# Five low-half subtractions of fc1's weights, from VectorE to GpSimd

### What is the reference?

```python
def reference(x, itok, W1, b1, v, gamma, beta, q1, s1, fb1, q2, s2, fb2):   # x: (16, 512, 512) float32
    # conditioning: pooled rows, with a mask that the type of the batch chooses
    scores = einsum('bsa,a->bs', tanh(einsum('bsd,da->bsa', x, W1) + b1), v)
    mask   = where(pt == 0, l <= j, where(pt == 1, l >= j, l != j))
    p      = softmax(where(mask, scores[:, None, :], -1e30))
    c      = einsum('bjl,bld->bjd', p, x) / mask.sum(-1)[..., None]
    # FFN on dequantised weights, 512 -> 2048 -> 512, groups of 128 rows
    h  = (c - mean(c)) * rsqrt(var(c) + 1e-5) * gamma + beta
    w1 = (q1 - 128) * s1          # s1 has one row per 128 rows of q1
    w2 = (q2 - 128) * s2
    z  = silu(h @ w1 + fb1) @ w2 + fb2
    return x + (c + 0.5 * z)
```

### Which lines change?

In the first FFN, VectorE no longer makes the low halves of fc1's units 4, 6, 8, 10 and 12. GpSimd makes them, with the same operands and counters, after batch 0's residual additions and before its four bias additions. All other steps keep their places.

```diff
-        DVE_LATE = {0: [("D1", 3), ("D2", 1), ("L1", 3)], 1: [("L2", 1), ("D1", 4)], 2: [("D2", 2), ("L1", 4)],
-                    3: [("L2", 2)], 4: [("D1", 6)], 5: [("D2", 4), ("L1", 6)], 6: [("L2", 4), ("D1", 8)],
-                    7: [("D2", 6), ("L1", 8)], 8: [("L2", 6)], 9: [("D1", 10)], 10: [("D2", 8), ("L1", 10)],
-                    11: [("L2", 8)], 14: [("D2", 10)], 15: [("D1", 12), ("L2", 10)], 16: [("D2", 12)], 17: [("L1", 12)],
+        DVE_LATE = {0: [("D1", 3), ("D2", 1), ("L1", 3)], 1: [("L2", 1), ("D1", 4)], 2: [("D2", 2)],
+                    3: [("L2", 2)], 4: [("D1", 6)], 5: [("D2", 4)], 6: [("L2", 4), ("D1", 8)],
+                    7: [("D2", 6)], 8: [("L2", 6)], 9: [("D1", 10)], 10: [("D2", 8)],
+                    11: [("L2", 8)], 14: [("D2", 10)], 15: [("D1", 12), ("L2", 10)], 16: [("D2", 12)], 
                     19: [("L2", 12)]}
...
             link(g.tensor_scalar(b2h[:], b2h[:], 0.5, None, ALU.mult))
-            stage_a(0, 0)
+            for J in range(NJ):
+                residual(0, 0, J)
+            for k0 in (4, 6, 8, 10, 12):
+                _, wf, hi, lo = w1_views(k0)
+                pool.wait_ge(w1_unit[k0], 2)
+                g.tensor_tensor(lo, wf, f32(hi), ALU.subtract).then_inc(w1_unit[k0], 1)
+            for J in range(NJ):
+                bias(0, 0, J)
```

### What does the profiler show before the change?

The page is one execution under the profiler, slowest core; times in us unless marked ns, Lnnn a source line. Parts: engine busy times, 40 slices in busy tenths (PEclk is TensorE's granted clock), DMA queues, the critical chain, the costliest instruction groups (busy, mean ns, idle before and its releaser), DMA issues.

```text
span 1587.8 us, 20995 instructions
## 1 busy us (share of the span) xinstructions
PE 1572.2 (99%) x7259; PEld 1270.0 (80%) x7259; DVE 952.1 (60%) x1918; ACT 431.8 (27%) x662; POOL 178.1 (11%) x156
## 2 busy tenths in 40 slices
PE   8999999999999999999999999999999999999999
PEld 6778788787887878788787887878878787887887
DVE  7896656655665565646666566556655656456522
ACT  3552222222232222312322223222322223123111
POOL 4101011110101101011110111101111010111100
PEclk9999999999999999999999999999999999999999
DMA  9803022040310404013040220403104040130200
GB/s 282 235 1 80 1 43 65 1 107 1 54 55 13 95 1 87 21 24 83 1 107 1 41 66 1 107 1 54 53 11 97 1 84 23 24 84 0 54 1 27
DMA packets 271311, 82.75 MB, mean 52 GB/s; under 512 B 247498, under 2 KB 248036, under 8 KB 270692
## 3 DMA queue, kind: packets, MB, share of 16 engines
q1 hardware_dynamic: 271152, 81.31, 21.7%
q10 hardware_dynamic: 52, 0.01, 0.0%
HBM read 49.83 MB, written 16.78 MB: 42 GB/s over the span
## 4 chain that ended last, share of the span: by engine, by line
PE 93%; DVE 5%; ACT 1%; issue 1%; DMA 0%; SPq 0%; DVEq 0%; ACTq 0%
PE y_ps L1045 14%; PE z_ps L1079 14%; PE z_ps L1080 14%; PE z_ps L1081 14%; PE y_ps L1046 14%; PE y_ps L1047 14%; PE a_ps L1009 1%; PE a_ps L1014 1%; PE a_ps L1011 1%; PE a_ps L1010 1%; PE a_ps L960 1%; PE a_ps L962 1%; PE a_ps L961 1%; PE a_ps L977 1%; PE a_ps L966 1%
## 5 line engine op out<-in xcount | busy, mean ns | idle before, releaser
L561 ACT ACTIVATE y_f<-y_ps,vec_cols 128x512 f32<-128x512 f32 x256 | 176.6, 690 | 905.5 <-PE y_ps L1047 894.6
L1045 PE MATMUL y_ps<-hT_hi,w_hi 128*128 128x512 f32 x1016 | 406.0, 400 | 0.7 <-DVE w_lo L835 0.6
L1079 PE MATMUL z_ps<-w_hi,y_hi 128*128 128x512 f32 x1024 | 399.2, 390 | 0.0
L1080 PE MATMUL z_ps<-w_lo,y_hi 128*128 128x512 f32 x1024 | 398.4, 389 | 0.0
L1081 PE MATMUL z_ps<-w_hi,y_lo 128*128 128x512 f32 x1024 | 398.4, 389 | 0.0
L1047 PE MATMUL y_ps<-hT_hi,w_lo 128*128 128x512 f32 x1016 | 396.6, 390 | 0.0
L1046 PE MATMUL y_ps<-hT_lo,w_hi 128*128 128x512 f32 x1016 | 396.6, 390 | 0.0
L849 DVE CAST y_hi<-y_f 128x512 fp32r<-128x512 f32 x240 | 109.6, 457 | 246.7 <-PE z_ps L1081 204.0
L1045 PEld LDWEIGHTS y_ps<-hT_hi,w_hi 128*128 128x128 f32 x1016 | 191.0, 188 | 59.3 <-issue 20.3
L1079 PEld LDWEIGHTS z_ps<-w_hi,y_hi 128*128 128x128 f32 x1024 | 192.2, 188 | 41.1 <-DVE y_lo L851 0.8
L1046 PEld LDWEIGHTS y_ps<-hT_lo,w_hi 128*128 128x128 f32 x1016 | 191.2, 188 | 41.9 <-issue 3.4
(11 more groups left out here) (208 smaller groups left out, 1202.7 us busy)
## 6 DMA issues: line engine op xcount, KB each, us to landing
x<-in_x_dram SPq DMA_DIRECT2D x64, 256.0 KB, 3.5
out_dram<-x SPq DMA_DIRECT2D x64, 256.0 KB, 2.2
x_cols<-in_x_dram SPq DMA_DIRECT2D x240, 64.0 KB, 2.2
h_cols<-scratch SPq DMA_DIRECT2D x224, 64.0 KB, 2.1
fc_codes<-in_L_ffn_fc_q_dram SPq DMA_DIRECT2D x8, 1024.0 KB, 15.4
fc_scaled<-in_L_ffn_fc_scales_dram SPq DMA_DIRECT2D x8, 1024.0 KB, 17.3
scratch<-in_L_cond_W_dram SPq DMA_DIRECT2D x1, 256.0 KB, 4.8
b2h<-in_L_ffn_fc_bias_dram SPq DMA_DIRECT2D x1, 256.0 KB, 15.6
```

The costliest lines, as they stand in the source:

```text
L561: nc.scalar.activation(y_f[k % 2][:], y_ps[k % 2][:], ACT.Silu, bias=b1[:, k:k + 1]).then_inc(silu_done, 1)
L1045: mm(o, w1_hi[:, c, cols], hT_hi[:, c, :], start=(c == 0), stop=False)
L1079: mm(z_ps[r][:], y_hi[k % 2][:, rows], w2_hi[:, k, :], start=(k == 0), stop=False)
L1080: mm(z_ps[r][:], y_hi[k % 2][:, rows], w2_lo[:, k, :], start=False, stop=False)
```

### What were the times without the change?

| what | value |
|---|---|
| time, median of 3 (lowest to highest) | 1590.62 us (1589.22 to 1591.48) |
| profiled execution | 1589.56 us, its span 1587.8 us |
| PE busy | 1572.2 us (99%), 7259 instructions |
| DVE busy | 952.1 us (60%) |
| ACT busy | 431.8 us (27%) |
| POOL busy | 178.1 us (11%) |
| 38 to 70 us: PE / DVE / POOL busy | 29.86 / 26.86 / 0 of 32 us |
| 70 to 80 us: PE / DVE / POOL busy | 7.98 / 8.29 / 7.40 of 10 us, granted clock 0.83 |
| 80 to 110 us: PE / DVE / POOL busy | 30.00 / 29.32 / 0 of 30 us |
| 110 to 130 us: PE / DVE / POOL busy | 18.84 / 18.34 / 5.32 of 20 us |

### Did it help?

Change in run time: +0.56%.

The changed kernel took 1598.25 us, median of 5 runs (1596.90 to 1601.57), beside 1589.68 us (1588.93 to 1591.48) for the kernel before. The ratio is 1.0056, 95% interval 1.0044 to 1.0067: 8.6 us slower. The direction and the range of the prediction held; the size did not, since a loss of 3.4 us was forecast.

What follows compares the result with a forecast made beforehand. TensorE, busy 99% of the span, was taken as the bound, fed by VectorE at the start. Costs of 13.4 less 11.7 us credit lose about 2 us, plus 1 to 2 us: 1594 us expected, range 1590 to 1598.5.

Steps and rivals of the forecast that it cites:

- TensorE is held up in the first FFN, by operations of VectorE: At the start, VectorE feeds TensorE almost without a pause; TensorE waits 2.4 us and 1.2 us for its results.
- The two engines slow each other, about 10 us on VectorE for the five subtractions: First FFN: VectorE loses a little under half of the time overlapped with GpSimd's subtractions, about 10 us.
- The credit of 11.7 us: Time given back: 8.2 us of subtractions off VectorE, 1.6 us from the old bias window, about 1.9 us from residual additions.
- the old bias window: 72.07 to 79.47 us in the kernel before, while GpSimd's four bias additions run; 1.6 us was to be given back.
- The two small credits: 1.6 us from the old bias window and about 1.9 us from residual additions that overlapped the splits of x.
- The bias additions moved to the tail cost 3.4 us there: Behind tile 12's subtraction, after about 106.7 us, they fall on splits of x that TensorE waits for: 3.4 us.
- The later low half of tile 4 and unit 12: The subtraction's longer latency ahead of tiles 4 and 12, with the bunching at the end, adds 1 to 2 us.
- The way to a faster kernel, the stall near 72 us vanishing: TensorE's 2 us stall and slower matmuls after it disappear, GpSimd's work fits VectorE's gaps: about 1587 us; chance of faster 0.09.

### Why the prediction had the direction and missed the size

The main cause of the 8.6 us is that VectorE's subtractions and products with two SBUF inputs stood still until the GpSimd instruction beside them ended, and four of the five GpSimd instructions were 2.4 us long and one 4.8 us. With the same subtractions on GpSimd cut into pieces of 128x256, the kernel took 1591.01 us instead of 1598.25.

- **TensorE is held up in the first FFN, by operations of VectorE: right.** The delay grew from 0.16 to 10.9 us between tiles 3 and 13 of the first FFN in the profiled pair, and only 1.1 us came after it.
- **The two engines slow each other, about 10 us on VectorE for the five subtractions: the amount right by luck, the mechanism wrong.** The prediction took the bias additions, of 1.3 us each, as a sample of a rate, "a little under half of the overlapped time". What it had sampled was a VectorE operation waiting for a short instruction to end. The trace of the kernel before held the sign: beside those additions two operations of 1.22 us and a copy of 0.16 us took 2.30, 2.30 and 1.24 us, each 1.1 us more, so the loss did not go with the length. In the changed kernel the five stalls were 1.68, 1.74, 1.73, 1.36 and 4.40 us, 10.9 us in all. GpSimd was to take up to 22 us for its five instructions beside VectorE; each time it started first, and they took 14.3 us. A rate spreads such a loss over everything; a block puts it whole on one operation. GpSimd started when ScalarE had finished a high half of the weights, and in the first three cases ScalarE's next high half made VectorE's next split ready some 0.5 us later, so that the split was blocked almost from GpSimd's start: the first delayed all that VectorE did next (TensorE waited 1.85 us for a projection's low part), and TensorE waited for the second and third themselves (2.12 and 3.25 us). A subtraction in pieces would make no difference under a rate, and it recovered 7.2 us.
- **The credit of 11.7 us is the step that failed.** The prediction set 8.2 us of removed VectorE work, 1.6 us from the old bias window and 1.9 us from residual additions against the costs, microsecond for microsecond. With the removed subtractions done by no engine the kernel took 1587.70 us, beside 1590.00 us for the kernel before: the 8.2 us are worth 2.3 us. Before two of VectorE's splits it had waited for ScalarE all along (1.02 and 1.64 us), before a third a new wait of 1.02 us took most of the time freed, and TensorE's stall of 2.0 us near 72 us stayed as it was. Costs of about 15 us less 11.7 gave 3.4 us. With 2.3 us in place of 8.2 and all else left, the same sum gives some 9 us, near the 8.6 us found; that it comes so near is in part luck, as its cost came from a rate that does not hold. From 1587.70 to 1598.25 us, what GpSimd's part costs by the runs is 10.6 us.
- **The two small credits were not priced by a run of their own.** In the traces VectorE lost 3.7 us in the old bias window, 1.1 us of it in a subtraction that moved. Beside the residual additions it lost 2.3 us before and 2.1 us after, so 0.2 us came back there and not 1.9.
- **The bias additions moved to the tail cost 3.4 us there: not borne out.** VectorE lost 2.4 us to them in the tail. With them back at 72 us the kernel took 1598.74 us. Its clock fell in three stretches of 10 us, and one of the five subtractions moved with them, so what the move does by itself is somewhat hidden, but it is not what makes the kernel slow.
- **The later low half of tile 4 and unit 12: no wait in the changed kernel.** TensorE waited for GpSimd's results only when they were cut into pieces, 1.28 and 1.42 us, because VectorE then slowed GpSimd.
- **TensorE's clock was left out of the sum.** In the changed kernel it stood at 1.2 GHz for longer: shortfalls of 5.1 us against 1.7 us before. Some 3 us of the 10.9 us in the profiled pair are the clock's, and the rest is TensorE's longer waits, 11.8 us against 4.1 us.
- **The way to a faster kernel, the stall near 72 us vanishing, did not come about.** It grew from 2.02 to 3.25 us, because that very split was blocked for 1.73 us, where a bias addition had held it for 0.5 us before.

### What carries over to other kernels?

Before moving work to GpSimd, look in VectorE's timeline for operations with two SBUF inputs that will start inside the new instruction: one that starts there costs the rest of that instruction, not a share of it (four of the five here ended 0.55 us after it, the fifth 0.01 us). If such work must go there, cut it into instructions no longer than the stall that the critical operation can bear, and give it the slack that it then needs itself (4.24 us in place of 2.4 us here). And don't credit the removed work at its duration: ask what the next operation on that engine waits for, as here ScalarE's high half, and credit only down to that.

### What was not expected of the hardware?

- A 128x4 operation of 0.16 us took 1.52 us and ended 0.01 us after GpSimd's instruction, while operations of 128x512 ended 0.55 us after it and not 0.69. Even the smallest operation is held when it has two SBUF inputs.
- One input did not always protect. The reduction with one input kept its 0.69 us inside a GpSimd instruction, but a copy of 128x8 went from 0.16 to 1.24 us beside the bias additions in the kernel before, and the cast of x, 128x512 and 0.42 us alone, took 0.83 us in the changed kernel and ended 0.28 us after the addition beside it, which ended at 130.63 us:

```profile
129.35 1.28 POOL L414 TENSOR_TENSOR x<-x,scratch 128x512 f32<-128x512 f32 x1 [2.66 <-ACT scratch L546]
130.08 0.83 DVE L704 CAST xs_hi<-x 128x512 fp32r<-128x512 f32 x1
```

- In one instruction, GpSimd's subtraction of 128x1024 took 2.34 to 2.41 us. Cut into four pieces beside VectorE it took 4.24 to 4.26 us in three cases and 3.36 us in the fourth.
- The length of a stall alone did not decide TensorE's clock. After a wait of 2.02 us near 73 us in the kernel before, it went to 1.2 GHz for some 3 us; after one of 2.01 us near 125 us, in the kernel with unit 12's subtraction back on VectorE, the stretch from 120 to 130 us shows 1.00. The changed kernel's wait of 3.25 us was followed by about 6 us at 1.2 GHz; one of 3.23 us in that other kernel by about 3 us (0.86 and 0.97 in the two stretches from 70 to 90 us, against 0.87 and 0.79). The Trainium skill, "TensorE: Matmul & The Clock Gate", Part 1, says that the clock is set by how busy the engine has been recently; here TensorE was busy for 9.63 us of the ten from 60 to 70 us ahead of the wait of 2.02 us, and for all ten from 110 to 120 us ahead of that of 2.01 us, which fits with it but doesn't test it.
